# Issuing the transfers of the maxima's rows from ScalarE instead of SyncE

## The edit

The two transfers of each half and the waits ahead of them leave SyncE's program. They are issued by ScalarE right behind its own copy, on ScalarE's queue, after a wait for that copy. SyncE still waits for the copy before it goes on to the padding and the weights.

```diff
@@ SyncE @@
             for b in range(B):
                 for half in range(2):
                     emptied(sp, "max", b, half)
-                    half_n = 2 * b + half
-                    if half_n == 0:
-                        sp.wait_ge(s["rows_zeroed"], 1)
-                    if half_n >= MAX_SLOTS:
-                        sp.wait_ge(s["s2_ready"], 2 * (half_n - MAX_SLOTS + 1) * JB)
-                    for at in (0, DH):
-                        sp.dma_start(neg_rows[at:at + 1, half_n % MAX_SLOTS, :].bitcast(F32),
-                                     neg_max[:, half_n, :].bitcast(F32)).then_inc(row_set[half_n], 16)
                     i = 2 * b + half - 1
@@ ScalarE, keep_max @@
                 filled(act, "max", b, half)
                 act.activation(neg_max[:, 2 * b + half, :], bank_misc[0:H, 0:P], ACT.Copy, scale=-1.0)\
                    .then_inc(s["misc_emptied"], 1)
+                half_n = 2 * b + half
+                if half_n == 0:
+                    act.wait_ge(s["rows_zeroed"], 1)
+                if half_n >= MAX_SLOTS:
+                    act.wait_ge(s["s2_ready"], 2 * (half_n - MAX_SLOTS + 1) * JB)
+                emptied(act, "max", b, half)
+                for at in (0, DH):
+                    act.dma_start(neg_rows[at:at + 1, half_n % MAX_SLOTS, :].bitcast(F32),
+                                  neg_max[:, half_n, :].bitcast(F32)).then_inc(row_set[half_n], 16)
```

## What the kernel has to compute

```python
q = (layernorm(x) @ W_q).reshape(b, n, HEADS, DIM_HEAD)      # x: 4 x 256 x 128
k = (context @ W_k).reshape(b, j, HEADS, DIM_HEAD)           # context: 4 x 256 x 96
v = (context @ W_v).reshape(b, j, HEADS, DIM_HEAD)
sim = einsum('bihd,bjhd->bhij', q, k) * scale                # masked keys: -max
out = einsum('bhij,bjhd->bihd', softmax(sim), v).reshape(b, n, INNER)
x = x + tanh(g_xattn[0]) * (out @ W_o + b_o)

xn = layernorm(x)
indices = argmax(softmax(xn @ Wr + br))                      # one expert per row
for i in range(8):                                           # E, D, H = 8, 128, 512
    xi = xn * (indices == i)
    acc = acc + relu(xi @ W1[i] + b1[i]) @ W2[i] + b2[i]
x = x + tanh(g_ffn[0]) * acc
```

## Baseline

| what | value |
|---|---|
| median of 3 runs | 153.97 us (153.73 to 154.14) |
| profiled execution: time, span | 153.7 us, 151.9 us |
| TensorE busy | 136.2 us, 90% |
| VectorE busy | 89.9 us, 59% |
| ScalarE busy | 75.1 us, 49% |
| GpSimd busy | 65.4 us, 43% |
| SyncE's queue (q1) | 15.94 MB, 37.1% of 16 DMA engines |
| ScalarE's queue (q10) | 0.79 MB, 2.1% |
| granted TensorE clock, mean | 0.976 |

### One profiled run, no edit

One profiled execution on the slowest core, in us unless ns is written; L12 is line 12 of the kernel. 1 busy time (PEld: TensorE's weight loads), 2 busy tenths in 40 slices (PEclk: granted clock), 3 DMA queues, 4 the chain that ended last, 5 costly groups with the idle time before them and its releaser, 6 DMA issues.

```text
span 151.9 us, 3521 instructions
## 1 busy us (share of the span) xinstructions
PE 136.2 (90%) x1203; PEld 112.5 (74%) x1203; DVE 89.9 (59%) x236; ACT 75.1 (49%) x185; POOL 65.4 (43%) x86
## 2 busy tenths in 40 slices
PE   5979868989999999999999899796959999999940
PEld 5958657758767877779666577485949999999940
DVE  0596985786658975789784675966711343433210
ACT  1545626667676466673647536201016555665700
POOL 7763003667863313333165333726400444554460
PEclk9999999999999999999999999999599999999995
DMA  4950000693945929669569450111143452000000
GB/s 125 234 151 0 5 1 0 221 289 120 325 103 195 306 74 310 165 165 286 144 195 289 99 184 0 37 39 69 69 121 115 136 137 85 9 25 29 19 0 0
DMA packets 20852, 18.52 MB, mean 122 GB/s; under 512 B 2915, under 2 KB 19088, under 8 KB 20836
## 3 DMA queue, kind: packets, MB, share of 16 engines
q1 hardware_dynamic: 18340, 15.94, 37.1%
q0 software_dynamic: 864, 1.58, 3.2%
q10 hardware_dynamic: 1632, 0.79, 2.1%
HBM read 8.10 MB, written 10.59 MB: 123 GB/s over the span
## 4 chain that ended last, share of the span: by engine, by line
PE 73%; DVE 9%; DMA 9%; issue 3%; ACT 2%; POOL 2%; SPq 0%; ACTq 0%; POOLq 0%
PE bank_pv L1080 9%; PE banks_s L1062 7%; PE banks_s L1232 5%; PE banks_s L1055 4%; PE bank_pv L1232 4%; PE bank_q L1248 4%; PE bank_misc L1248 4%; PE bank_misc L1093 4%; PE bank_pv L1084 4%; DMA wq_sb<-in_L_xattn_W_q_dram 3%; PE banks_s L1020 3%; PE banks_s L1024 3%; DVE maxima L708 2%; PE bank_misc L976 2%; PE bank_q L976 2%
## 5 line engine op out<-in xcount | busy, mean ns | idle before, releaser
L438 POOL TENSOR_TENSOR p_sum<-probs 128x512 f32<-128x512 f32 x16 | 20.7, 1291 | 41.8 <-ACT probs L563 35.9
L563 ACT ACTIVATE probs<-banks_s,mask_bias 128x512 f32<-128x512 f32 x32 | 21.3, 685 | 10.2 <-PE banks_s L1062 10.2
L708 DVE TENSOR_REDUCE maxima<-banks_s 128x4 f32<-128x1024 f32 x16 | 19.6, 1223 | 10.7 <-PE banks_s L1024 10.5
L1080 PE MATMUL bank_pv<-probs,v_sb 128*64 128x256 f32 x128 | 17.3, 392 | 0.0
L494 POOL DMA_INDIRECT out_dram<-a_place,probs x7 | 7.5, 1067 | 16.7 <-DVE a_place L936 16.7
L932 DVE COPY w_tile<-w_sb 128x516 f32 x15 | 6.4, 430 | 13.3 <-issue 7.9
L612 ACT ACTIVATE xsT<-banks_s 128x128 f32<-128x128 f32 x15 | 4.1, 277 | 20.0 <-PE banks_s L1222 20.0
L1080 PEld LDWEIGHTS bank_pv<-probs,v_sb 128*64 128x64 f32 x128 | 7.7, 136 | 4.5 <-ACT probs L563 0.4
L533 ACT ACTIVATE qk_hi<-bank_q 128x512 fp32r<-128x512 f32 x13 | 7.8, 598 | 5.3 <-PE bank_q L978 5.2
L702 DVE TENSOR_TENSOR qk_lo<-bank_q,qk_hi 128x512 fp32r<-128x512 f32 x13 | 8.9, 687 | 2.4 <-ACT qk_hi L533 2.1
L1055 PE MATMUL banks_s<-neg_rows,first_rows 64*128 64x512 f32 x32 | 8.0, 493 | 2.4 <-DVE maxima L708 1.4
(11 more groups left out here) (223 smaller groups left out, 339.4 us busy)
## 6 DMA issues: line engine op xcount, KB each, us to landing
routed<-pad SPq DMA_DIRECT2D x13, 642.5 KB, 6.8
w_sb<-in_L_ffn_W_dram SPq DMA_DIRECT2D x4, 768.0 KB, 6.9
rows<-routed SPq DMA_DIRECT2D x8, 128.5 KB, 2.1
w_sb<-in_L_ffn_W_dram SPq DMA_DIRECT2D x2, 512.0 KB, 5.5
probs<-routed SPq DMA_DIRECT2D x6, 128.5 KB, 2.2
x_sb<-in_x_dram SPq DMA_DIRECT2D x2, 256.0 KB, 4.7
ctx_sb<-in_ctx_dram ACTq DMA_DIRECT2D x2, 192.0 KB, 5.0
wq_sb<-in_L_xattn_W_q_dram ACTq DMA_DIRECT2D x1, 256.0 KB, 4.8
```

What stands on the lines that cost most here:

```text
L438: pool.tensor_tensor(p_sum[:, n % 2, :], probs[:, n % 2, 0, :], probs[:, n % 2, 1, :], ALU.add)\
L563: act.activation(probs[:, n % 2, jb, :].rearrange("p (k n) -> p k n", k=2), banks_s2[:, :, jb * S:(jb + 1) * S], ACT.Exp, bias=mask_bias[: ...
L708: dve.tensor_reduce(maxima[:, b, 2 * hp:2 * hp + 2, :].rearrange("p h n -> p (h n)"), banks_max(m)[:, :, :].rearrange("p k (n j) -> p (k n ...
L1080: pe.matmul(dst[DH * k:DH * (k + 1), 0:S], v_sb[:, b % 2, jb, h * DH:(h + 1) * DH], probs[:, n % 2, jb, k * S:(k + 1) * S], start=(jb == 0 ...
```

## Measured

New time over old: 1.1106, so slower.

The changed kernel takes 172.51 us (median; 169.96 to 174.3) against 153.91 us for the kernel before on the same chip: 18.6 us more, a ratio of 1.1106 with an interval of 1.0994 to 1.1218. It is slower, and far outside the range. The profiled execution shown here took 174.3 us, above the median, and the ratio leaves out the two longest executions.

What follows compares the result with a forecast made beforehand. TensorE was taken to bound the attention stage, with the rows' landing nearly or really its last wait. ScalarE's delay at nothing and about 1.7 us for later landings, on top of 153.97 us, gave 155.7 us, range 153.7 to 158.3.

Steps and rivals of the forecast that it cites:

- ScalarE's hold-up of some 1.3 us a set: Attention stage: issuing a pair delays ScalarE's logarithm and exponentials by about 1.3 us, still just ahead of TensorE; priced at nothing.
- The bulk, which followed the rows by 1.38 us: SyncE's padding or weights, issued 1.38 us after the rows, would start with the copy's end and share the DMA engines.
- A set lands 0.5 to 1.5 us later: Estimated later landing per set of maxima rows, from 4.5 us for a 0.5 KB ScalarE-queue transfer at the start against 3.01.
- Some 0.6 us are hidden in three or four sets, and nothing in the three exposed ones: Attention stage: about 0.6 us of the later landing was taken as hidden in three or four sets, none in three exposed.
- 1.5 to 5 us, of which about 1.7 us: Total loss forecast from later landings less what is hidden, 1.5 to 5 us; about 1.7 us was added to 153.97 us.

## Afterwards

### Why the prediction was wrong

The main cause is that SyncE's bulk transfers, the padding and the experts' weights, now start together with the rows of maxima. While the DMA engines are busy with that bulk the rows' transfers land late, seven times, and TensorE, which had at most 1.8 us to spare there, stands waiting. The second transfer of a set took 4.42 to 6.20 us to land in the changed kernel; before, it took 1.8 us in five of these seven sets and 2.92 and 3.01 us in two. With the bulk held back until the rows had landed, and all else as in the changed kernel, the time was 154.81 us against 154.69 us before: the whole loss gone.

Point by point:

- *ScalarE's hold-up of some 1.3 us a set costs nothing, as slack takes it up.* Right. In the changed kernel ScalarE took 1.31 to 1.91 us for a pair of issues, and in the set looked at its exponentials ended 3.3 us before the scores began. In the run with the bulk held back that hold-up remained, and the ratio to the kernel before was 1.0026 (0.998 to 1.0072).
- *The bulk, which followed the rows by 1.38 us, now starts with them and delays them.* Right, and shown from both sides. Started together the kernel takes 172.5 us. With the bulk 1.87 us behind the rows, on the other queue, it took 155.9 us against 154.69 us.
- *A set lands 0.5 to 1.5 us later.* This is the step that failed. Seven sets took 36.09 us on the chain of waits, 5.16 us each, against 14.8 us for the same seven before: each landed 1.5 to 3.9 us later, 3.0 us in the mean and 21.3 us in all. The estimate had both ends wrong. It set out from 3.01 us, which was one of the two latest landings, where five of seven took 1.8 us. And it rested on a small transfer on ScalarE's queue during the loads at the start, which landed in 4.5 us; a load of another shape beside other traffic was no measure for this one.
- *Some 0.6 us are hidden in three or four sets, and nothing in the three exposed ones.* This was off as well, the other way. Before, TensorE waited for rows in two of the seven sets, and in the other five the rows had landed 1.0 to 1.8 us before the scores began, 8.2 us together. The 21.3 us of later landing less these 8.2 us are 13.1 us, and TensorE's waits for rows grew by 12.5 us, from 0.6 to 13.1 us. Had this slack been as small as forecast, the loss would have been larger still.
- *1.5 to 5 us, of which about 1.7 us.* The terms do not add up to that: three exposed sets at 1.5 us and four at 1.5 - 0.6 us are 8.1 us, not 5 us, so the range was too narrow by its own sum. I took nearly the bottom of it with no row that favoured it.
- *The clock was not in the sum at all.* Behind a wait of 3.34 us TensorE was granted 0.79 of its clock over the next 14.35 us; 16 matmuls of the output projection that took 1.98 us on the chain before took 3.53 us. This lies between the engine's two levels, 1.2 and 2.4 GHz, as a mean over the stretch. With the waits filled by matmuls the clock stayed at 1.00 in the attention and the kernel took 167.97 us, against a median of 172.86 us for the changed kernel beside it, though some fillings held up the scores themselves. In the two profiled executions of the changed kernel the waits grew by 12.5 and 8.9 us and TensorE's busy time by 9.2 and 3.9 us. So the waits are the larger part of the loss, and the clock's part stays open, since single executions of the changed kernel went from 166.5 to 178.5 us.

How the rows and the bulk share the engines is less clear. The 16 DMA engines were over 90% busy, nearly all of it with the bulk, from 38.25 to 44.25 us, and the rows issued from 37.19 on landed at 42.66; from 65.25 to 71.0 us with a landing at 69.26; from 102.25 to 104.75 us with a landing at 105.64. In these three sets the rows so land late in the bulk's run or behind it, and not ahead of it. The Trainium skill, page "DMA: Bandwidth & Descriptors", section "Queues, rings and completion order", says that each DMA engine takes turns between the queues that have work for it, a packet at a time. That agrees with the traces in that a queue of one's own gave the rows no precedence; single turns are not seen in any run here, so why the rows lose as much as they do is argued at most, not shown.

### What to carry to other kernels

A short transfer that an engine waits for is protected by what is issued after it, not by whose queue it is on: here the order "rows, then bulk" in one program was worth 18.6 us. Whoever moves such a transfer to another engine should keep the bulk's issuer behind it, by a wait for its landing (154.81 us) or at least for the instruction behind its issue (155.9 us). Before pricing a delay on a path with little slack, here none to 1.8 us, read the landing and the slack at every place where it comes back and not at one, and add that TensorE may run the work behind a wait at a lower clock (0.79 of it behind 3.34 us here).

### What the hardware showed that was not expected

- A pair of transfers of 4 KB each, issued together with bulk transfers of 512 to 768 KB on another queue, landed 4.2 to 6.2 us after the second one's issue in two executions of the changed kernel, with values that differ from set to set and between the two. With the bulk behind it on the same queue it took 1.8 us at five sets and 2.92 and 3.01 us at two; at these two it took 3.10 and 3.63 us on ScalarE's queue with the bulk held back. What makes them late isn't shown.
- A head start of 1.87 us was nearly enough: the scores of the set looked at began with no wait, and the last set landed in 3.97 us, against 3.63 us with the bulk held back until the landing.
- Whether the granted clock fell behind a wait didn't go by the wait's length alone: it stayed at 1.00 behind 2.64 us, and was 0.88 in the stretch behind 1.43 us, in the same execution.
- The spread of the time grew with the waits: 153.2 to 155.5 us for the kernel before, 166.5 to 178.5 us for the changed kernel beside it, the longer executions at the lower mean clock, and 167.25 to 168.51 us once the waits were filled with matmuls.
- ScalarE issues such a transfer as fast as SyncE: 0.66 us in the median of 16 issues, against 0.64 us.
